# Tokens and weights handed over with the contraction axis first, in a fused attention and mixture-of-experts kernel

**Profiler page.** The page is one execution under the profiler, slowest core; times in us unless marked ns, Lnnn a source line. Parts: engine busy times, 40 slices in busy tenths (PEclk is TensorE's granted clock), DMA queues, the critical chain, the costliest instruction groups (busy, mean ns, idle before and its releaser), DMA issues.

```text
span 2173.0 us, 53996 instructions
## 1 busy us (share of the span) xinstructions
PE 1808.8 (83%) x17104; PEld 1287.2 (59%) x17104; DVE 1595.2 (73%) x3572; ACT 1356.9 (62%) x3265; POOL 1242.9 (57%) x1206
## 2 busy tenths in 40 slices
PE   4999898889888888889878997998888789988920
PEld 3555555555544544555445887897777678777820
DVE  3878878888878888887864545565457678778888
ACT  1556665666564555565445876887767678788820
POOL 1003455444643664546634777777777777778860
PEclk8999999999998999999988999999999999999965
DMA  4455667666755865566667765655689899889977
GB/s 137 114 159 173 210 224 227 192 206 213 237 173 170 283 215 190 181 202 212 207 191 255 245 194 188 215 186 196 214 289 307 298 301 324 293 279 369 349 241 249
DMA packets 242891, 495.04 MB, mean 228 GB/s; under 512 B 47800, under 2 KB 140415, under 8 KB 232848
## 3 DMA queue, kind: packets, MB, share of 16 engines
q1 hardware_dynamic: 158720, 299.30, 44.5%
q0 software_dynamic: 58368, 163.70, 20.5%
q10 hardware_dynamic: 25536, 28.58, 3.9%
HBM read 284.54 MB, written 234.04 MB: 239 GB/s over the span
## 4 chain that ended last, share of the span: by engine, by line
PE 42%; DVE 21%; DMA 12%; issue 10%; POOL 8%; ACT 5%; SPq 2%; ACTq 1%; POOLq 0%; DVEq 0%
DVE mn L1664 6%; POOL y_tokens L904 5%; PE ps L1026 5%; DMA ynum<-attention 4%; PE ps L1145 3%; DMA y_tokens<-work,yidx 3%; PE ps L1146 3%; PE ps L1165 3%; PE ps L1147 3%; PE ps L1051 3%; PE ps L1077 3%; PE ps L1091 3%; PE ps L1104 2%; POOL x_sorted L886 2%; PE ps L1037 2%
## 5 line engine op out<-in xcount | busy, mean ns | idle before, releaser
L1301 ACT ACTIVATE pT<-ps 128x512 f32<-128x512 f32 (+2 forms) x1008 | 666.7, 701 | 312.2 <-PE ps L1079 250.4
L886 POOL DMA_INDIRECT x_sorted<-xhl,idx x512 | 530.3, 1036 | 474.5 <-DVE xhl L1739 232.7
L1664 DVE TENSOR_REDUCE mn<-ps 128x1 f32<-128x512 f32 (+3 forms) x704 | 412.4, 632 | 57.9 <-PE ps L1053 55.5
L1145 PE MATMUL ps<-pT,gu_hi 128*128 128x256 f16 (+1 forms) x1600 | 373.1, 251 | 53.9 <-ACT pT L1301 53.2
L1146 PE MATMUL ps<-pT,gu_hi 128*128 128x256 f16 (+1 forms) x1600 | 372.1, 251 | 0.0
L1147 PE MATMUL ps<-pT,gu_lo 128*128 128x256 f16 (+1 forms) x1600 | 371.6, 251 | 0.0
L1051 PE MATMUL ps<-stacks 96*128 96x512 bf16 (+3 forms) x1024 | 274.6, 310 | 81.6 <-DVE mn L1664 41.2
L904 POOL DMA_INDIRECT y_tokens<-work,yidx x264 | 277.5, 1051 | 79.8 <-issue 58.6
L1077 PE MATMUL ps<-stacks 99*128 99x512 bf16 (+3 forms) x1024 | 283.1, 306 | 22.8 <-ACT pT L1301 18.4
L1079 PE MATMUL ps<-maskk,identb 128*128 128x128 bf16 x1024 | 222.5, 222 | 0.0
L1145 PEld LDWEIGHTS ps<-pT,gu_hi 128*128 x1600 | 158.6, 99 | 80.9 <-issue 67.8
(11 more groups left out here) (255 smaller groups left out, 3842.9 us busy)
## 6 DMA issues: line engine op xcount, KB each, us to landing
stacks<-y_tokens SPq DMA_DIRECT2D x64, 1024.0 KB
stacks<-qk_parts SPq DMA_DIRECT2D x128, 192.0 KB
qk_parts<-pbuf SPq DMA_DIRECT2D x31, 768.0 KB, 4.1
stacks<-qk_parts SPq DMA_DIRECT2D x128, 128.0 KB
attention<-yev ACTq DMA_DIRECT2D x64, 256.0 KB
stacks<-x_sorted SPq DMA_DIRECT2D x52, 304.0 KB, 3.8
x_sorted<-pads_h SPq DMA_DIRECT2D x99, 152.0 KB
pbuf<-x_sorted SPq DMA_DIRECT2D x40, 304.0 KB
```

The costliest lines, as they stand in the source:

```text
L886: pool.indirect_dma_start(xsort[g][:, :], bass.IndirectOffsetOnAxis(ap=at, axis=0), xhl_rows[:, t, :], None).then_inc(s_scat, 16)
L1145: mmul(o, w_hi[k], x_hi[k], start=k == 0, stop=False)
L1301: return nc.scalar.activation(o, i, f, **k)
L1664: V.tensor_reduce(mn[:, tt, h0:h0 + nh], ps[:, odd_bank("max", at, m), 0:nh * n].rearrange("p (a n) -> p a n", a=nh), axis=AX.X, op=ALU.ma ...
```

**Starting point.**

- median of 3 executions: 2184.89 us (2176.04 to 2189.03)
- the profiled execution: its own time, its span: 2174.78 us, 2173.0 us
- TensorE busy (PE): 1808.8 us, 83%
- VectorE busy (DVE): 1595.2 us, 73%
- ScalarE busy (ACT): 1356.9 us, 62%
- GpSimd busy (POOL): 1242.9 us, 57%
- mean granted TensorE clock: 0.946

**Task.**

```python
q, k, v = heads(wq, bq), heads(wk, bk), heads(wv, bv)      # heads(w, b): x @ w.T + b
q, k = _apply_rope(q, cos, sin), _apply_rope(k, cos, sin)
att = softmax(where(causal, q @ k.T * scale, -inf))
x = layernorm(x + (att @ v) @ wp.T + bp)
comb = top-8 of softmax(x @ gate_w.T), made to sum to 1    # 32 experts
for guw, dw, w_e in zip(gate_up_w, down_w, comb.T):        # (256 x 256), (256 x 128)
    g, u = split(x @ guw.T)
    acc = acc + (u * silu(g)) @ dw.T * w_e[:, None]
out = layernorm(x + acc)
```

**Modification.** The host hands over `x_t` (each batch's tokens as channels x tokens, beside `x`, which the residual still reads), the four projection weights and the gate weights as (128 partitions, 2, columns) with the contraction axis on the partitions, query and key in the order of the rotary halves, and `down_t` as (expert, 128, 256). They are loaded straight into `xcols`, `wqT`, `wkT`, `wvT`, `wpT`, `gateT` and the work rows. TensorE's transposes of tokens, projections, gate and down rows, and ScalarE's copies out of PSUM behind them, are gone; ScalarE now reads the down rows from SBUF. The tokens of batch i + 2 are loaded at slot 12 of batch i by SyncE; before, GpSimd loaded them at slot 2 into `xin`. ScalarE waits for its own second read of the down rows before it issues the next load. The jobs "x" and "dn" take no PSUM bank any more, so the turn of banks 3 to 6 shifts for all others. The constants are loaded between the query and key weights and the other three. (Many `wait(e, s, v)` became `e.wait_ge(s, v)` where v is always positive: the same instruction.)

```diff
@@ odd_plan
-    for kc in range(NC):
-        take(0, "x", 0, kc)
...
                         take(i, "gu", p + E * stage - 1)
-                        take(i, "dn", p + E * stage - 1)
...
-                    if e in SLOT_X and nxt:
-                        take(i, "x", i + 1, SLOT_X.index(e))
@@ load_rows
-            eng.dma_start(rows_dn(e % 2), down_w[e].rearrange("(m p) f -> p m f", p=P)).then_inc(s_drow[e % 2], 16)
+            eng.dma_start(rows_dn(e % 2), down_t[e]).then_inc(s_drow[e % 2], 16)
@@ sync
+            def columns_in(b):
+                wait(sp, s_p1q, 4 * b)
+                wait(sp, s_p1v, 2 * b)
+                sp.dma_start(xcols[:, :, :], x_t[b].rearrange("(k p) t -> p k t", p=P)).then_inc(s_xT, 16)
+
+            columns_in(0)
+            for dst, src in ((wqT, wq_t), (wkT, wk_t)):
+                sp.dma_start(dst[:, :, :], src).then_inc(s_wnat, 16)
             sp.dma_start(ident[:, :], ident_h).then_inc(s_id, 16)
-            for n, src in enumerate((wq, wk)):
-                for r in range(2):
-                    sp.dma_start(x1T[:, n, r * C:(r + 1) * C],
-                                 src.rearrange("(h r j) c -> r j h c", h=H, r=2)[r]).then_inc(s_wnat, 16)
-            sp.dma_start(wv_nat, wv.rearrange("(m p) c -> p m c", p=P)).then_inc(s_wnat, 16)
-            sp.dma_start(wp_nat, wp.rearrange("(m p) c -> p m c", p=P)).then_inc(s_wnat, 16)
-            sp.dma_start(gate_nat, gate_w).then_inc(s_wnat, 16)
             constants()
+            for dst, src in ((wvT, wv_t), (wpT, wp_t), (gateT, gate_t)):
+                sp.dma_start(dst[:, :, :], src).then_inc(s_wnat, 16)
...
             write_parts(0, 0)
             write_parts(0, 1)
+            columns_in(1)
             load_stack(0)
...
+                    if e == SLOT_X_IN and i + 2 < NB:      # SLOT_X_IN = 12
+                        columns_in(i + 2)
@@ gpsimd
-            load_x(0)
-            load_x(1)
...
-                if e == 2 and i + 2 < NB:
-                    load_x(i + 2)
@@ tensor
-            pe.wait_ge(s_id, 16)
             pe.wait_ge(s_wnat, N_WNAT)
-            for n, m in enumerate((0, 1)):
-                xpose4(n, lambda k: x1T[:, m, (k % 2) * C + (k // 2) * P:(k % 2) * C + (k // 2) * P + P]).then_inc(s_wT, 1)
-            for n, nat in enumerate((wv_nat, wp_nat)):
-                xpose4(2 + n, lambda k: nat[:, k % 2, (k // 2) * P:(k // 2) * P + P]).then_inc(s_wT, 1)
-            for n in range(2):
-                last = nc.tensor.transpose(ps[:, 4, n * E:(n + 1) * E], gate_nat[:, n * P:(n + 1) * P], ident[0:E, 0:E])
-            last.then_inc(s_wT, 1)
-            pe.wait_ge(s_wev, 5)
...
-                    pe.wait_ge(s_drow[n % 2], 16 * (n // 2 + 1))
-                    k = odd.take(s_dev, 2 * n + 2, "dn", n)
-                    for j in range(2):
-                        last = nc.tensor.transpose(ps[:, k, j * P:(j + 1) * P], rows_dn(n % 2)[:, j, :], ident[:, :])
-                    last.then_inc(s_dtr, 1)
...
-            def p1_transpose(b, kc):
-                wait(pe, s_xin, 16 * (b + 1))
-                k = odd.take(s_xT, 2 * b + kc + 1, "x", b, kc)
-                xpose4(k, lambda n: xin[:, n, kc * P:(kc + 1) * P]).then_inc(s_p1t, 1)
...
-                wait(pe, s_xT, 2 * b + 2)
+                wait(pe, s_xT, 16 * (b + 1))
...
-                    if e in SLOT_X and nxt:
-                        p1_transpose(i + 1, SLOT_X.index(e))
@@ scalar
-            for n, dst in enumerate((wqT, wkT, wvT, wpT)):
-                act.wait_ge(s_wT, n + 1)
-                actv(dst[:, :, :].rearrange("p a b -> p (a b)"), ps[:, n, :], ACT.Copy).then_inc(s_wev, 1)
-            act.wait_ge(s_wT, 5)
-            actv(gateT[:, :, :].rearrange("p a b -> p (a b)"), ps[:, 4, 0:2 * E], ACT.Copy).then_inc(s_wev, 1)
...
-                    act.wait_ge(s_dtr, n + 1)
+                    act.wait_ge(s_drow[n % 2], 16 * (n // 2 + 1))
                     act.wait_ge(s_mm, n + 1)
-                    actv(products(n, 1)[:, 0, :], ps[:, odd_bank("dn", n), 0:C], ACT.Copy, scale=mm[:, n:n + 1]).then_inc(s_dev, 1)
+                    actv(products(n, 1)[:, 0, :], rows_dn(n % 2), ACT.Copy, scale=mm[:, n:n + 1]).then_inc(s_dev, 1)
...
-                    actv(sizes(n % 2), ps[:, odd_bank("dn", n), 0:C], ACT.Abs, scale=mm[:, n:n + 1]).then_inc(s_dev, 1)
+                    actv(sizes(n % 2), rows_dn(n % 2), ACT.Abs, scale=mm[:, n:n + 1]).then_inc(s_dev, 1)
                     if n + 2 < E:
+                        act.wait_ge(s_dev, 2 * n + 2)
                         load_rows(act, n + 2)
...
-            def x_out(b, kc):
-                wait(act, s_p1t, 2 * b + kc + 1)
-                actv(xcols[:, kc, :], ps[:, odd_bank("x", b, kc), :], ACT.Copy).then_inc(s_xT, 1)
```

More of the change, by code:

```diff
@@ L37 @@
 LAST_UNIT = [max(u for u, unit in enumerate(SUNITS) if unit[0] == s) for s in range(NT)]
-SLOT_X = (0, 1)
+SLOT_X_IN = 12
 SLOT_Q = (2, 3)
@@ L42 @@
 SLOT_K = (6, 7)
-SLOT_X_OUT = (0, 1)
 SLOT_ROPE_Q = (2, 3)
@@ L337, in odd_bank, with build @@
     return ODD_BANK[job]
-def build(nc, x, wq, bq, wk, bk, wv, bv, wp, bp, gate_w, gate_up_w, down_w,
+def build(nc, x, x_t, wq_t, bq, wk_t, bk, wv_t, bv, wp_t, bp, gate_t, gate_up_w, down_t,
           cos_t, sin_t, ident_h, mask_h, route_h, pads_h, out, NB=B):
@@ L453, in build @@
         first_parts = pT[1][:, :, :].rearrange("p h t -> p (h t)").bitcast(BF16).rearrange("p (a r t) -> p a r t", r=2, a=3)
-        wv_nat, wp_nat = (pT[0][:, k, :].rearrange("p (m c) -> p m c", m=2) for k in range(2))
-        gate_nat = pT[1][0:E, 0, 0:C]
         def flat(v):
@@ L496, in build @@
         s_set = sem("s_set"); s_id = sem("s_id"); s_ones = sem("s_ones")
-        s_wT = sem("s_wT"); s_wev = sem("s_wev")
         s_sv = sem("s_sv"); s_mid = sem("s_mid")
         s_scl = sem("s_scl"); s_str = sem("s_str"); s_shi = sem("s_shi"); s_slo = sem("s_slo")
-        s_mm = sem("s_mm"); s_dtr = sem("s_dtr"); s_dev = sem("s_dev"); s_dm = sem("s_dm")
+        s_mm = sem("s_mm"); s_dev = sem("s_dev"); s_dm = sem("s_dm")
         s_fin = sem("s_fin"); s_rb = sem("s_rb"); s_rcb = sem("s_rcb")
         s_dsc = sem("s_dsc"); s_dhi = sem("s_dhi"); s_dlo = sem("s_dlo")
-        s_xin = sem("s_xin"); s_p1t = sem("s_p1t"); s_xT = sem("s_xT")
+        s_xT = sem("s_xT")
         s_p1q = sem("s_p1q"); s_rope = sem("s_rope"); s_pp = sem("s_pp"); s_rot = sem("s_rot"); s_part = sem("s_part"); s_rest = sem("s_rest"); s_spl2 = sem("s_spl2"); s_qkw = sem("s_qkw")
@@ L539, in build @@
         N_CST = 16 * (2 + 4 + 3 + 2 + 1)
-        N_WNAT = 16 * (4 + 3)
+        N_WNAT = 16 * 5
         N_SET = 12
@@ L575, in rows_dn @@
         def rows_dn(r):
-            return work[:, 1024 + r * 256:1024 + (r + 1) * 256].rearrange("p (m f) -> p m f", m=2)
+            return work[:, 1024 + r * 256:1024 + (r + 1) * 256]
         def sizes(r):
@@ L671, in load_stack @@
                 if g == 0:
-                    wait(sp, s_qkw, 32 * (b + 1))
+                    sp.wait_ge(s_qkw, 32 * (b + 1))
                 wait(sp, s_st, NU * (m - 2))
@@ L682, in max_rows @@
             def max_rows(m):
-                wait(sp, s_mr, m + 1)
+                sp.wait_ge(s_mr, m + 1)
                 sp.dma_start(qs[KS:KX, m % 3, :, :], mrow[:, :]).then_inc(s_md[m % 3], 16)
@@ L694, in denominators_in @@
             def denominators_in(b):
-                wait(sp, s_yw, 64 * (b + 1))
+                sp.wait_ge(s_yw, 64 * (b + 1))
                 wait(sp, s_rw, 16 * b)
@@ L700, in reciprocals_out @@
             def reciprocals_out(b):
-                wait(sp, s_yr, b + 1)
+                sp.wait_ge(s_yr, b + 1)
                 sp.dma_start(rec_dram[b], den[:, :]).then_inc(s_rw, 16)
             def reciprocals_in(b):
-                wait(sp, s_rw, 16 * (b + 1))
+                sp.wait_ge(s_rw, 16 * (b + 1))
                 wait(sp, s_yn, 2 * b)
@@ L721, in write_parts @@
             def write_parts(b, n):
-                wait(sp, s_pp, 2 * b + n + 1)
+                sp.wait_ge(s_pp, 2 * b + n + 1)
                 sp.dma_start(parts_dram[b, n].rearrange("(q j) h t -> (j h) q t", q=6),
@@ L862, in _ @@
         def _(pool):
-            def load_x(b):
-                wait(pool, s_p1t, 2 * b)
-                pool.dma_start(xin[:, :, :], x[b].rearrange("(n p) c -> p n c", p=P)).then_inc(s_xin, 16)
             def rsqrt(b):
@@ L874, in store_x1 @@
             def store_x1(b):
-                wait(pool, s_x1, NT * (b + 1))
+                pool.wait_ge(s_x1, NT * (b + 1))
                 pool.dma_start(x1_dram[b].rearrange("(n p) c -> p n c", p=P), x1[:, :, :]).then_inc(s_x1s, 16)
@@ L1056, in max_transpose @@
             def max_transpose(at):
-                wait(pe, s_spl, at + 1)
+                pe.wait_ge(s_spl, at + 1)
                 k = odd.take(s_mr, at + 1, "turn", at)
@@ L1096, in project @@
             def project(b, v):
-                wait(pe, s_bias, 9)
+                pe.wait_ge(s_bias, 9)
```

(56 more changed lines are left out.)

**Predicted.** In batches with weight preparation TensorE and VectorE were both taken as near the limit, the pacing one changing by slot. Tokens 6, down rows 7 and start 4 us sum to 17: 2185 - 17 = 2168 us, 2150 to 2184 eight times in ten.

**Effect.** The kernel now needs 1.2% less time.

| | before | after |
|---|---|---|
| median (executions) | 2178.12 us (7) | 2156.37 us (7) |
| range | 2175.72 to 2189.03 | 2146.05 to 2167.11 |
| ratio, 95% interval | 1 | 0.9884 (0.9861 to 0.9906) |
| the profiled execution, its span | 2174.78, 2173.0 us | 2155.9, 2154.1 us |
| busy PE / DVE / ACT / POOL, us | 1808.8 / 1595.2 / 1356.9 / 1242.9 | 1789.0 / 1595.9 / 1339.6 / 1223.1 |

What follows compares the result with a forecast made beforehand.

Steps and rivals of the forecast that it cites:

- the token transposes stand where VectorE rules: Slots 0 and 1 of 15 batches: freed TensorE time mostly becomes waiting for VectorE; 6 of some 20 us saved.
- the down transposes are on the chain and count in full, 7 us: Weight preparation: 0.22 us on the chain behind the gate-and-up transposes, 32 pairs, counted whole with ScalarE's shorter wait; 7 us saved.
- The start, 4 us: Before the first projection: 24 transposes and copies go, but three weights land later and TensorE starts cold; 4 us saved.
- the shifted turn of banks is a way to lose, 2190 us: PSUM banks: TensorE waits for slower readers, some 1.5 us in each of 15 batches, leaving about 2190 us; slower: 0.08.

Runs made afterwards that it cites:

- e1_old_turn: Kernel after the change, but the removed token and down-row jobs still count in the turn of PSUM banks 3 to 6; 2173.36 us, ratio 0.9964.
- e8_down_in_turn: Kernel after the change, but only the removed down-row jobs still count in the turn of the banks; 2157.7 us, ratio 0.989.
- e5_new_turn_alone_mended: Kernel before with all its work, banks in the new turn, token transposes borrowing the bank one further on, down rows one beside it; 2177.05 us, ratio 0.9999.

**Why the forecast had the right sign and too small a size.**

**The main cause.** The change made the kernel 1.16% faster (0.9884, 0.9861 to 0.9906) chiefly because the token jobs (the transposes of the next batch's tokens and ScalarE's copies of them) no longer take any of the PSUM banks 3 to 6, which all side jobs share in a fixed turn, and not because TensorE had less to do. With all the removed work still gone, but the old turn kept (the token and down-row jobs only counted in it), the kernel took 0.9964 of before (0.9942 to 0.9987). With only the down-row jobs counted it took 0.989 (0.9852 to 0.9929). These two intervals don't overlap, so the tokens' two places per batch are worth about 0.7%, some 16 us. With TensorE's token transposes put back, but no bank held by them and nothing copied, it took 0.9884 (0.9842 to 0.9926). Leaving the turn is not enough while a bank is still held: with the whole token jobs put back beside the new turn (load by GpSimd, transposes, a bank held until ScalarE has copied it), it took 0.9994, and the kernel before with all its work, its token jobs likewise holding banks beside the new turn, took 0.9999.

**How the banks cost time.** Before it writes into a bank TensorE waits until the job that used it four turns earlier has been read out. In slot 1 of the kernel before the last scores waited 0.69 us for VectorE, the query projections behind them came late, and VectorE waited for these in its turn (0.29 and 1.95 us in batch 11; after the change not at all and 1.52 us). From VectorE's making of the token rows' indices (slot 28) to its second query rotation (slot 3) the kernel before took 13.37 us in batch 11, with the work gone and the old turn kept 13.37 too, after the change 12.56, and with the idle transposes put back 12.56. Over thirteen batches the change saved 12.0 us there, with the old turn kept 1.5. After the change TensorE has 0.80 us to spare ahead of the first query projection. The idle transposes fit into that and cost nothing; with the old turn the bank wait of 1.34 us doesn't fit; and with the token jobs beside the new turn, the transposes and three waits of 0.20, 0.19 and 0.35 us for their bank and their copies don't fit either, and the stretch took 13.78 us. That is why the gains of the work and of the turn don't add.

The second part is the clock. A prepared batch is one in which experts' weights are scaled and transposed beside the attention. In slot 3 of all eight such batches TensorE waited 1.67 us until VectorE had read the gate-and-up bank (`gu_lo`). In five of them the granted clock from slot 2 to slot 6 was then 0.88 on average, and the stretch took 14.8 us; in the other three it stayed at 1.00, and the stretch took 13.2. After the change there was no such wait, no drop, and no stretch above 12.3 us. By this count the clock is some 8 of the 18.1 us saved there. In the trace before every drop there followed the wait for a bank: in all five batches the clock read 1.00 from slot 2 to the wait's end and 0.50 to 0.65 over the 3.3 to 4.0 us that began 1.1 us behind it. But the wait alone is not enough: with the old turn and no work the clock fell in four of eight batches, with the down-row jobs alone counted in one of eight, and the same 1.67 us wait was there in all of them. In the kernels without that wait it fell in none.

**That the token transposes stand where VectorE rules: right in kind, too dear in size.** The forecast counted a quarter to a third of TensorE's 20 us, 6 us. The runs show none of it: with the old bank turn kept, TensorE's wait for VectorE grew from 0.69 to 1.34 us when the 0.65 us of transposes were taken away, and with the transposes put back alone the stretch from slot 28 to slot 3 was that of the kernel after to 0.01 us in batch 11. The total time, 0.9884 in both, resolves some 9 us only.

**That the down transposes are on the chain and count in full, 7 us: too dear.** With the down rows loaded and transposed as before, the kernel took 2149.28 us, ratio 0.988 (0.9833 to 0.9927), no slower than without them, within some 10 us. They cost 3.8 us between slots 2 and 6 of the eight prepared batches; whether the rest of the batch gives this back isn't resolved. That a row stands on the chain of waits shows that it ended last once, not that its removal shortens the span.

**The start, 4 us: the right sign, the size not resolved.** The first projection started 3.99 us earlier, but the first eight took 6.57 us in place of 5.75 (the eight behind them 3.60 in both). With nothing ahead of them, TensorE loaded the weights of the first ones 0.85 us apart until 19.4 and 0.43 us apart from 20.1 on; in the kernel before, with the 24 transposes ahead, the same two paces met at 22.4. And the first scores began at 46.33 us before and at 43.29 after. Two kernels with the old start began them at 42.73 and 46.11, six others with the new start at 41.70 to 43.32. The means differ by 2.4 us.

**That the shifted turn of banks is a way to lose, 2190 us: the step that failed.** The forecast saw that taking jobs out would shift the banks of all others, but entered that only as a risk, and put it at nothing in the sum. It is where the gain came from: some 16 us for the tokens' two places. The trace before shows the waits for banks: 15.7 us for `gu_lo` in 16 pieces of at most 1.7 us, and 40.9 us until VectorE had reduced the maxima's bank, in 60. They shrank with the same four banks: between the kernel with the work gone and the old turn and the kernel after, which do the same work, the waits for `gu_lo` fell from 16.0 us to none and those for the maxima from 33.4 to 14.8. Those of the kernel before could be read beforehand (total, times, longest):

```profile
PE ps L1051 <- DVE mn L1664: 40.9, 60, 3.0
...
PE ps L1051 <- DVE gu_lo L1588: 15.7, 16, 1.7
```

**The missing term.** 6 + 7 + 4 = 17 us were forecast. The runs say about 0 for TensorE's token time, 0 to 4 for the down rows, 2 to 3 for the start, and some 16 us for the tokens' places in the turn, which the sum did not have. So of the three terms only some 2 to 7 us are borne out, and that the measured time still fell among those held likely is luck. In the profiled executions 5.4 us turned into VectorE's wait for the attention numerators, 17.8 us before and 23.2 after.

**What stays open.** How much of a token job's cost is the bank held until ScalarE's copy, and how much ScalarE's and GpSimd's own part, was not separated: no run had ScalarE's copies or GpSimd's loads back alone. Why the clock fell after some of the waits of 1.67 us and not after others is not known, and how often it does is known from one profile of each kernel only.

**What to carry to other kernels.**

Where many jobs share a few PSUM banks in a fixed turn, taking a job out changes the partner of every other job. Read the waits by what they wait for: a wait on one reader that comes back in every batch pointed here to a bank pairing (1.67 us in slot 3 of all eight prepared batches, in the kernel before, `e1_old_turn` and `e8_down_in_turn`, and in none after the change). But its length is not its price: here a wait of 1.67 us in each of eight batches, where it came back alone and the clock held, made its stretch only 0.7 us longer, while one of 0.69 us in slot 1 was costly (13.37 us from slot 28 to slot 3 in batch 11, after the change 12.56). What decided was how much time TensorE had to spare at the next place where it waits for VectorE (0.80 us ahead of the first query projection after the change). Ask of each job taken off an engine what else it held: here the tokens' two places in the turn were worth some 16 us, and TensorE's time for their transposes nothing that shows. And to price an engine's time alone, put the work back with its result unread: it tells in one run, within that run's interval, whether that time counts.

**What was not expected of the hardware.**

- The new turn of banks with all the work in place was worth 0.01% (0.9999), the removed work in the old turn 0.36%, and both together 1.16%: the gains don't add.
- ScalarE read the down rows slower from SBUF than from PSUM: 504 and 501 ns in place of 472 and 481 for 128x256 elements. The two groups of the kernel after, then those of before:

```profile
L1268 ACT ACTIVATE dn<-work,prep 128x256 f32<-128x256 f32 x32 | 16.1, 504 | 0.0
L1268 ACT ACTIVATE prep<-work,prep 128x256 f32<-128x256 f32 x32 | 16.0, 501 | 0.0
```
```profile
L1301 ACT ACTIVATE prep<-ps,prep 128x256 f32<-128x256 f32 x32 | 15.4, 481 | 0.0
L1301 ACT ACTIVATE dn<-ps,prep 128x256 f32<-128x256 f32 x32 | 15.1, 472 | 0.0
```
- The 24 transposes at the start did not settle how fast the projections behind them ran. VectorE's first read of a projection came 3.90 us after the projections' start in the kernel before (18.09 to 21.99) and 3.90 us after the change (14.10 to 18.00), where nothing ran ahead of them. But in the kernel before with the new turn alone, mended (`e5_new_turn_alone_mended`), with the same transposes ahead, it came after 2.11 us (16.96 to 19.07), and the eight matmuls took 3.70 us:

```profile
16.96 3.70 PE L1028 MATMUL ps<-xcols,wqT 128*128 128x512 f32 x8 [0.74 <-ACT xcols L1303]
```

  The granted clock reads 1.00 in these stretches of all three, so the profiles don't show what made the difference.
